# Attention of a graph-network and mixture-of-experts block: which engine splits each block of probabilities, and how many score banks

## The chip, the cores and the metric

The kernel runs on one core of one Trainium2 chip. The metric is the time of one execution on the device in microseconds. Three runs before the change took 2046.13, 2046.87 and 2048.93 us. Engines are named as in the profile: PE is the matrix engine (PEld its weight loads), DVE is VectorE, ACT is ScalarE, POOL is GpSimd, SP the engine that issues most DMAs.

## What is computed

A graph layer (edges gathered, summed per node, a gated update), then a block with three attentions over 1250 rows of width 512, 8 heads of 64, and an MLP. The change touches only the attentions:

```
att = softmax(q @ k.T * HD**-0.5)        # per head; causal in the second
o = att @ v
```

The first is the "spatial" self-attention, the second the "temporal" causal one, the third crosses the two results. All is computed to nearly f32 precision: each f32 operand is split into an f16 high part and an f16 low part (what the high part leaves), and products are made of high and low parts.

## The kernel before, in words

Each head's scores are made transposed, keys on the 125 partitions and up to 500 queries in the free dimension, in **units** of one PSUM bank (`score_units`): 25 units per head in attention 1 and 3, 15 in attention 2. Heads are numbered 0 to 7 and run one after another; within a head every engine walks through steps u = 0, 1, ... in an order written out by hand (the functions `head` of each engine). A unit n, counted over all attentions, goes through four stages:

- `scores` (L922, PE): two or more matmuls into a bank of the ring `S_BANKS` = (0, 1, 7). It runs `AHEAD` = 3 units ahead of the weighing.
- `exps` (ACT). If n is odd: the exponential in f32 to SBUF (L1194) and again in f16 (L1196). If n is even: in f16 to SBUF (L1199) and in f32 back into the bank (L1200).
- the **low part**, exact minus f16. Odd n: GpSimd (L663, `probability_lows`), from SBUF. Even n: VectorE (`prob_low`, L1592), from the bank.
- `weigh` (L950, PE): 12 small matmuls of the high and low parts against the values into an output bank.

A bank is free for the next score when ScalarE has read it (odd n) or when VectorE has made the low (even n); that is the wait ahead of each score. Beside the units PE makes the **maxima** of the next head (L899, from two banks `M_BANKS`), which VectorE reduces (L1600): 25 per head in attention 1 and 3, in steps 2 to 18, and 18 in attention 2, in steps 1 to 8. When all are in, VectorE reduces them once more (L1606), PE turns them (L966), and VectorE makes the shift rows of the next head in two halves (`shifts`, L1612), without which its first score may not start. VectorE's order within a step is: normalise outputs that are due, the low of unit u+1, the maxima of step u, output lows that are due, a half of the shifts. PE's order is: score of unit u+`AHEAD`, maxima, weigh(u), output transposes that are due (L974, into bank 6; ScalarE and VectorE split them at L1205 and L1638), turn.

SP loads the next head's operands by DMA (L496, L498) once the current head's first score is done. GpSimd also prepares 4 chunks of weights per attention in 12 steps (L619, L623, L627), one after every second low until they are used up, from head 1 on. Head 7 has no next head and so no maxima.

## Time and profile before

| what | value |
|---|---|
| median of 3 runs | 2046.87 us |
| profiled execution | 2044.92 us |
| its span | 2042.6 us |
| PE busy | 1738.6 us (85%) |
| DVE busy | 1148.1 us (56%) |
| ACT busy | 939.5 us (46%) |
| POOL busy | 799.1 us (39%) |
| granted clock of PE, mean | 0.941 |

The span runs from the first to the last instruction; the execution's time has some 2 us around it. A share over the whole span averages over stages with different limits, so for this change the stages of attention are read apart: about 796 to 1046, 1202 to 1380 and 1497 to 1749 us. Busy time of PE includes the modelled end of pipelined matmuls.

### The profile page before, as it was taken

How to read it: one execution, taken by the hardware profiler on the slowest of the kernel's cores; microseconds unless marked ns; L12 is line 12 of the kernel's file. 1: busy time of each engine (PE TensorE's matmuls, PEld its weight loads, DVE VectorE, ACT ScalarE, POOL GpSimd, SP SyncE). 2: the span in 40 equal slices, each digit the busy share in tenths (PEclk: the TensorE clock that was granted, in tenths of full speed). 3: DMA queues.
4: the chain of work that ended last, by engine and by line, in shares of the span. 5: the costliest groups of instructions: out<-in, count | busy, mean ns of one | idle time of the engine just before them, and what ended most of it. 6: DMA issues, size and time to landing. Idle time of an engine off the chain costs nothing.

```text
span 2042.6 us, 41718 instructions
## 1 busy us (share of the span) xinstructions
PE 1738.6 (85%) x13975; PEld 1122.3 (55%) x13975; DVE 1148.1 (56%) x1874; ACT 939.5 (46%) x1714; POOL 799.1 (39%) x775
## 2 busy tenths in 40 slices
PE   3699999779995797988898977788888888849998
PEld 2366565435555454666654556664556666525565
DVE  6566565630058446888833366773578887583200
ACT  2233333322110644888764436672268888235400
POOL 5576666431300501544473014334035444594000
PEclk9899999989995698999999989998999999859999
DMA  4576676410001411212111012223111212221000
GB/s 111 153 189 168 159 180 164 98 40 16 21 0 66 162 30 32 51 28 52 48 45 44 19 35 60 64 56 118 43 42 43 50 29 53 91 77 32 0 25 25
DMA packets 79614, 139.02 MB, mean 68 GB/s; under 512 B 31200, under 2 KB 37122, under 8 KB 78712
## 3 DMA queue, kind: packets, MB, share of 16 engines
q1 hardware_dynamic: 40828, 76.68, 15.0%
q0 software_dynamic: 35840, 41.15, 7.8%
q10 hardware_dynamic: 2800, 19.20, 2.5%
q8 instruction: 97, 1.59, 0.3%
q14 instruction: 49, 0.40, 0.1%
HBM read 93.18 MB, written 12.80 MB: 52 GB/s over the span
## 4 chain that ended last, share of the span: by engine, by line
PE 57%; DVE 24%; DMA 5%; issue 5%; ACT 4%; SPq 2%; POOL 1%; DVEq 1%; ACTq 0%; POOLq 0%
PE twin L694 19%; DVE mxs L1600 10%; PE twin L722 6%; PE twin L772 5%; PE twin L922 5%; DVE pages L1592 4%; PE twin L795 4%; PE twin L778 3%; PE twin L899 3%; DMA pages<-pages 3%; PE twin L1008 3%; PE twin L844 2%; PE twin L950 2%; SPq L496 1%; PE twin L828 1%
## 5 line engine op out<-in xcount | busy, mean ns | idle before, releaser
L663 POOL TENSOR_TENSOR pages<-pages 125x500 f16<-125x500 f32 x260 | 290.0, 1115 | 642.6 <-ACT pages L1196 642.2
L694 PE MATMUL twin<-pages,slots 128*128 128x500 f16 (+1 forms) x2304 | 421.9, 346 | 32.3 <-DVE pages L1309 7.5
L922 PE MATMUL twin<-pages 128*125 128x500 f16 (+7 forms) x1312 | 330.0, 350 | 56.8 <-DVE pages L1592 51.0
L1600 DVE TENSOR_REDUCE mxs<-twin 125x1 f32<-125x500 f32 (+2 forms) x544 | 328.1, 640 | 73.6 <-PE twin L899 73.2
L694 PEld LDWEIGHTS twin<-pages,slots 128*128 x2304 | 227.4, 99 | 226.9 <-issue 53.1
L1309 DVE TENSOR_TENSOR pages<-scratch,pages 128x500 f32 (+1 forms) x180 | 131.6, 743 | 251.0 <-ACT pages L1060 244.7
L639 POOL DMA_INDIRECT pages<-proj_d,turns x160 | 198.8, 1243 | 109.6 <-PE twin L778 56.0
L899 PE MATMUL twin<-pages 128*125 128x500 f16 (+3 forms) x624 | 179.9, 351 | 50.6 <-DVE mxs L1600 30.1
L1592 DVE TENSOR_TENSOR pages<-twin,pages 125x500 f16<-125x500 f32 x260 | 171.7, 662 | 77.1 <-ACT twin L1200 76.8
L619 POOL TENSOR_SCALAR stage<-stage 128x512 f32<-128x512 f32 x113 | 85.5, 756 | 303.4 <-DMA stage<-in_spinT 154.1
L1194 ACT ACTIVATE pages<-twin 125x500 f32<-125x500 f32 x260 | 156.3, 601 | 97.0 <-PE twin L922 94.7
L1199 ACT ACTIVATE pages<-twin 125x500 f16<-125x500 f32 x260 | 156.5, 602 | 59.0 <-PE twin L922 56.3
L1126 ACT ACTIVATE pages<-twin 125x1024 f16<-125x1024 f32 x80 | 81.9, 1024 | 205.9 <-PE twin L778 205.9
L922 PEld LDWEIGHTS twin<-pages 128*125 128x125 f16 (+1 forms) x1312 | 134.4, 139 | 76.3 <-DVE pages L1592 53.9
L1200 ACT ACTIVATE twin<-twin 125x500 f32<-125x500 f32 x260 | 157.1, 604 | 0.0
L1196 ACT ACTIVATE pages<-twin 125x500 f16<-125x500 f32 x260 | 155.5, 598 | 0.0
L899 PEld LDWEIGHTS twin<-pages 128*125 128x125 f16 x624 | 82.4, 138 | 131.2 <-DVE mxs L1600 85.6
L1414 DVE SCALAR_TENSOR_TENSOR pages<-twin,pages 125x1024 f16<-125x1024 f32 x80 | 98.0, 1225 | 93.2 <-ACT pages L1126 93.2
L950 PEld LDWEIGHTS twin<-turns,pages 125*128 125x128 f16 x3060 | 128.7, 99 | 38.6 <-POOL pages L663 9.5
L950 PEld LDWEIGHTS twin<-pages 125*128 125x128 f16 x3060 | 131.1, 99 | 26.9 <-issue 2.2
L950 PE MATMUL twin<-turns,pages 125*128 125x65 f16 x3060 | 137.6, 193 | 3.6 <-POOL pages L663 2.6
L950 PE MATMUL twin<-pages 125*128 125x65 f16 x3060 | 139.2, 194 | 0.0
(193 smaller groups left out, 2354.7 us busy)
## 6 DMA issues: line engine op xcount, KB each, us to landing
pages<-pages SPq DMA_DIRECT2D x144, 156.2 KB, 3.0
pages<-in_eaT SPq DMA_DIRECT2D x40, 250.0 KB, 5.3
stage<-in_m1T SPq DMA_DIRECT2D x16, 256.0 KB, 6.0
stage<-in_m2T SPq DMA_DIRECT2D x16, 256.0 KB, 2.7
pages<-pages SPq DMA_DIRECT2D x12, 317.4 KB
turns<-pages SPq DMA_DIRECT2D x12, 317.4 KB
stage<-in_wihT SPq DMA_DIRECT2D x12, 256.0 KB, 3.2
stage<-in_whhT SPq DMA_DIRECT2D x12, 256.0 KB, 2.7
```

Source lines behind the costliest of these rows:

```text
L639: pool.indirect_dma_start(gath[:, slot_, :], None, proj_d, bass.IndirectOffsetOnAxis(ap=srcs[:, n * GE + q:n * GE + q + 1], axis=0)).then_ ...
L663: pool.tensor_tensor(exps16(x, n, w, 1), exps32(x, n, w), exps16(x, n, w, 0), ALU.subtract).then_inc(p_low, 1)
L694: mm = pe.matmul(bank[c][:, 0:w], slot(u)[:, s, k, bass.ds(i * 128, 128)], split(xp)[:, r, k, n0:n0 + w], start=(m == 0), stop=(m == len(t ...
L899: mm = pe.matmul(o, l, r, start=(m == 0), stop=(m == len(todo) - 1), skip_group_check=True)
L922: mm = pe.matmul(o, l, r, start=(m == 0), stop=(m == len(todo) - 1), skip_group_check=True)
L950: mm = pe.matmul(o_, l, r, start=(u in firsts and m == 0), stop=(u in x["ends"] and m == len(todo) - 1), skip_group_check=True)
L1194: act.activation(exps32(x, n, w), b[0:P, 0:w], ACT.Exp, scale=QK_SCALE)
L1196: act.activation(exps16(x, n, w, 0), b[0:P, 0:w], ACT.Exp, scale=QK_SCALE).then_inc(s_exp, 1)
L1199: act.activation(exps16(x, n, w, 0), b[0:P, 0:w], ACT.Exp, scale=QK_SCALE)
L1200: act.activation(b[0:P, 0:w], b[0:P, 0:w], ACT.Exp, scale=QK_SCALE).then_inc(s_exp, 1)
L1592: dve.tensor_tensor(exps16(x, n, w, 1), bank[S_BANKS[n % 3]][0:P, 0:w], exps16(x, n, w, 0), ALU.subtract).then_inc(d_low, 1)
L1600: dve.tensor_reduce(mxs[:, par, t:t + len(pieces), k0 // 500], b[0:P, 0:len(pieces) * w].rearrange("p (a n) -> p a n", a=len(pieces)), AX. ...
```

## The change

Units are no longer dealt by the parity of n but by their place u in the head (`at["by"]`), and there are three kinds:

- `dve`: as an even unit before.
- `low`: as an odd unit before.
- `wide`: ScalarE makes only the f32 exponential to SBUF; GpSimd makes the f16 high part by a copy and then the low part.

In the steps with maxima the kinds go wide, dve, wide, low (causal: wide, low), elsewhere dve, wide, dve. Per head of attention 1 and 3 that makes 12 wide (1, 2, 4, 6, 8, 10, 12, 14, 16, 18, 19, 22), 9 dve (0, 3, 7, 11, 15, 20, 21, 23, 24) and 4 low (5, 9, 13, 17); in attention 2 it makes 6 wide (1, 3, 5, 7, 10, 13), 5 dve (0, 9, 11, 12, 14) and 4 low (2, 4, 6, 8). The ring has four banks (0, 1, 6, 7), output transposes take their turn in it, and scores run four units ahead. The f32 exponentials move to another buffer (`scratch`, 4 slots), the f16 ones have 7 slots. GpSimd's weight steps come at fixed places, two per head in heads 1 to 6.

```diff
-R32, R16 = 3, 5
-AHEAD = 3
+R32, R16 = 4, 7
+AHEAD = 4
...
+            busy = [e for e in range(nu) if at["early"][e]]
+            inner, outer = (("wide", "low") if at["causal"] else ("wide", "dve", "wide", "low")), ("dve", "wide", "dve")
+            at["by"] = [inner[(u - busy[0]) % len(inner)] if busy[0] <= u <= busy[-1] else outer[u % 3] for u in range(nu)]
...
-        S_BANKS, M_BANKS, O_BANKS = (0, 1, 7), (2, 5), (3, 4)
+        S_BANKS, M_BANKS, O_BANKS = (0, 1, 6, 7), (2, 5), (3, 4)
+        NS = len(S_BANKS)
...
+                spare = (11, 12) if x["causal"] else (20, 24)
...
-                        if n % 2:
+                        if BY[n] != "dve":
                             w = sum(piece[2] for piece in x["units"][u][1])
                             pool.wait_ge(s_exp, n + 1 + 3)
+                            if BY[n] == "wide":
+                                pool.wait_ge(s_pv, n - R16 + 1 + R16)
+                                pool.tensor_copy(exps16(x, n, w, 0), exps32(x, n, w)).then_inc(p_high, 1)
+                                pool.wait_ge(p_high, WIDE[n] + 1)
                             pool.tensor_tensor(exps16(x, n, w, 1), exps32(x, n, w), exps16(x, n, w, 0),
                                                ALU.subtract).then_inc(p_low, 1)
-                            if n % 4 == 1 and 0 < h < H - 1 and steps:
-                                steps.pop(0)()
+                        if u in spare and 0 < h < H - 1 and steps:
+                            steps.pop(0)()
...
+                def bank_free(kind, n):
+
+                    was = held(kind, n)
+                    if was and was[0] == "rows":
+                        pe.wait_ge(o_ev, was[1] + 1 + 1)
+                    elif was and BY[was[1]] != "dve":
+                        pe.wait_ge(s_exp, was[1] + 1 + 3)
+                    elif was:
+                        pe.wait_ge(d_low, RANK[was[1]] + 1 + 2)
...
-                    if n % 2:
-                        act.wait_ge(p_low, n // 2 - R32 + 1 + R32)
+                    if BY[n] == "wide":
+                        act.wait_ge(p_low, RANK[n] + 1)
+                        act.activation(exps32(x, n, w), b[0:P, 0:w], ACT.Exp, scale=QK_SCALE).then_inc(s_exp, 1)
+                    elif BY[n] == "low":
+                        act.wait_ge(p_low, RANK[n] + 1)
```

`held(kind, n)` is the use that had the same bank four uses earlier (`score_uses` lists scores and output transposes in PE's order), `RANK` counts units of the same engine, `WIDE` the wide ones.

Three places in the instructions' order. GpSimd, before, in attention 1 from head 0 into head 1 (L663 is the low part, L619 and L623 are weight steps; in brackets what is waited for):

```order
L663 TENSOR_TENSOR pages<-pages 125x500 [waits s_exp] x13
L619 TENSOR_SCALAR stage<-stage 128x512 [waits w_ld1,f_mm]
L663 TENSOR_TENSOR pages<-pages 125x500 [waits s_exp] x2
L623 CAST slots<-stage 128x512 [waits w_sc]
L663 TENSOR_TENSOR pages<-pages 125x500 [waits s_exp] x2
```

The same engine now, from unit 17 of head 1 to its end (L707 is the copy, L709 the low part):

```order
L709 TENSOR_TENSOR pages<-scratch,pages 125x500 [waits s_exp]
L707 CAST pages<-scratch 125x500 [waits s_pv,s_exp]
L709 TENSOR_TENSOR pages<-scratch,pages 125x500 [waits p_high]
L707 CAST pages<-scratch 125x500 [waits s_pv,s_exp]
L709 TENSOR_TENSOR pages<-scratch,pages 125x500 [waits p_high]
L660 TENSOR_SCALAR stage<-stage 128x512 [waits w_ld1,f_mm]
L707 CAST pages<-scratch 125x500 [waits s_pv,s_exp]
L709 TENSOR_TENSOR pages<-scratch,pages 125x500 [waits p_high]
L664 CAST slots<-stage 128x512 [waits w_sc]
```

Every wide unit is two instructions in a row, the second waiting for the first; units 18 and 19 are both wide, and a weight step follows unit 19 and another unit 22.

VectorE, before, in the middle of head 0 of attention 1 (L1592 is the low part, L1600 a reduction of the maxima):

```order
L1592 TENSOR_TENSOR pages<-twin,pages 125x500
L1600 TENSOR_REDUCE mxs<-twin 125x1 x3
L1592 TENSOR_TENSOR pages<-twin,pages 125x500
L1600 TENSOR_REDUCE mxs<-twin 125x1 x3
```

And now (L1648 is the low part, L1656 the reduction):

```order
L1648 TENSOR_TENSOR pages<-twin,pages 125x500
L1656 TENSOR_REDUCE mxs<-twin 125x1 x6
L1648 TENSOR_TENSOR pages<-twin,pages 125x500
```

There is a low after every six reductions instead of every three.

VectorE at the end of the same head, before (L1606 the last reduction, L1612 the halves of the shifts):

```order
L1606 TENSOR_REDUCE mx<-mxs 125x10
L1592 TENSOR_TENSOR pages<-twin,pages 125x500
L1612 SCALAR_TENSOR_TENSOR pages<-twin,blockdiag 10x625 x2
```

And now (L1662, L1648, L1668):

```order
L1662 TENSOR_REDUCE mx<-mxs 125x10
L1648 TENSOR_TENSOR pages<-twin,pages 125x500
L1668 SCALAR_TENSOR_TENSOR pages<-twin,blockdiag 10x625
L1648 TENSOR_TENSOR pages<-twin,pages 125x500
L1668 SCALAR_TENSOR_TENSOR pages<-twin,blockdiag 10x625
```

A low now stands between the halves in every head; before it did so in the odd-numbered ones.

## Rows read from the trace of the kernel before

**Rows 1.** Busy time by stage; us, then each engine's, PE clock, DMA.
```profile
796.13:1021.88 225.75, 200.53 (x2754) 147.88 (x2753) 186.72 (x332) 184.59 (x358) 107.69 (x100) 0.99 0.20 45
1021.88:1046.00 24.12, 23.00 (x364) 16.78 (x362) 10.22 (x19) 23.48 (x49) 14.08 (x13) 1.00 0.01 2
1201.62:1367.34 165.72, 132.47 (x1757) 103.64 (x1755) 118.58 (x248) 104.71 (x218) 64.06 (x65) 0.94 0.26 62
1367.34:1379.60 12.26, 11.40 (x191) 9.43 (x190) 6.29 (x14) 12.26 (x29) 7.25 (x7) 1.00 0.01 1
1496.62:1725.11 228.49, 201.34 (x2768) 148.15 (x2767) 187.07 (x333) 185.38 (x359) 108.36 (x100) 0.99 0.20 46
1725.11:1749.20 24.09, 22.52 (x361) 16.57 (x360) 10.21 (x20) 22.91 (x48) 14.08 (x13) 1.00 0.01 2
```

**Rows 2.** PE's waits: who for whom, us in total, times, longest.
```profile
PE twin L922 <- DVE pages L1592: 51.0, 109, 1.0
PE twin L899 <- DVE mxs L1600: 30.1, 46, 1.3
PE twin L899 <- DMA pages<-pages: 19.6, 15, 2.5
```

**Rows 3.** Order of time, attention 1, even head; start us, us, what.
```profile
934.90 0.64 PE L922 MATMUL twin<-pages 128*125 128x500 f16 x2 [0.32 <-DVE pages L1592]
...
935.79 1.26 DVE L1600 TENSOR_REDUCE mxs<-twin 125x1 f32<-125x500 f32 x2 [0.36 <-PE twin L899]
...
936.97 0.67 DVE L1592 TENSOR_TENSOR pages<-twin,pages 125x500 f16<-125x500 f32 x1
...
937.69 0.64 PE L922 MATMUL twin<-pages 128*125 128x500 f16 x2 [0.32 <-DVE pages L1592]
```

**Rows 4.** Order of time, attention 1, odd head, VectorE.
```profile
901.31 0.67 DVE L1592 TENSOR_TENSOR pages<-twin,pages 125x500 f16<-125x500 f32 x1
...
901.90 1.87 DVE L1600 TENSOR_REDUCE mxs<-twin 125x1 f32<-125x500 f32 x3
...
903.68 0.67 DVE L1592 TENSOR_TENSOR pages<-twin,pages 125x500 f16<-125x500 f32 x1
```

**Rows 5.** GpSimd: subtraction's durations (min/median/max), then weight steps in order.
```profile
L663 POOL TENSOR_TENSOR pages<-pages x256: 657/1133/1140, 795.9 to 1739.3; 125x500 f16<-125x500 f32 x122, 125x250 f16<-125x250 f32 x4, 125x375 f16<-125x375 f32 x2
...
1051.89 0.62 POOL L619 TENSOR_SCALAR stage<-stage 128x512 f32<-128x512 f32 x1
1052.57 0.61 POOL L623 CAST slots<-stage 128x512 f16<-128x512 f32 x1
1053.26 1.15 POOL L627 TENSOR_TENSOR slots<-stage,slots 128x512 f16<-128x512 f32 x1
1054.50 0.62 POOL L619 TENSOR_SCALAR stage<-stage 128x512 f32<-128x512 f32 x1
```

**Rows 6.** Order of time outside attention: VectorE beside a GpSimd pass.
```profile
1061.74 0.68 DVE L1309 TENSOR_TENSOR pages<-scratch,pages 128x500 f32 x1 [2.38 <-ACT pages L1060]
...
1061.84 1.60 POOL L627 TENSOR_TENSOR slots<-stage,slots 128x512 f16<-128x512 f32 x1
```

**Rows 7.** Order of time, shifts at the end of a head.
```profile
919.40 0.80 DVE L1612 SCALAR_TENSOR_TENSOR pages<-twin,blockdiag 10x625 f16<-10x625 f32 x1 [0.36 <-PE twin L966]
...
920.23 0.68 DVE L1592 TENSOR_TENSOR pages<-twin,pages 125x500 f16<-125x500 f32 x1
...
920.94 0.80 DVE L1612 SCALAR_TENSOR_TENSOR pages<-twin,blockdiag 10x625 f16<-10x625 f32 x1
```

**Rows 8.** Order of time, attention 2, heads 1 to 2, PE.
```profile
1249.87 0.61 PE L922 MATMUL twin<-pages 128*125 128x500 f16 x2
...
1250.70 0.61 PE L922 MATMUL twin<-pages 128*125 128x500 f16 x2
...
1253.36 0.27 PE L899 MATMUL twin<-pages 128*125 128x125 f16 x1 [2.05 <-DMA pages<-pages]
...
1254.26 1.07 PE L922 MATMUL twin<-pages 128*125 128x500 f16 x2
```

More of the change, by code:

```diff
@@ L424, in due, with score_uses @@
                     yield before, c
+        def score_uses(x):
+            nu = len(x["units"])
+            order = [(h, h // 2, h % 2) for h in range(H)]
+            uses = [("unit", x["u0"] + u) for u in range(AHEAD)]
+            for h in range(H):
+                for u in range(nu):
+                    if u + AHEAD < nu or h + 1 < H:
+                        uses.append(("unit", x["u0"] + h * nu + u + AHEAD))
+                    for hd, c in pairs_due(x, u, 4, order[h], order[h - 1] if h else None):
+                        uses.append(("rows", x["p0"] + NC * hd[1] + c))
+            for u in range(nu, nu + 6):
+                for hd, c in due(x, u, 4, order[H - 1], None):
+                    uses.append(("rows", x["p0"] + NC * hd[1] + c))
+            return uses
         def head_loop(body):
@@ L1637, in output_low @@
                     dve.wait_ge(o_hi, n + 1)
[L1638 removed]
+                    dve.tensor_tensor(lo, score_bank("rows", n)[:, 0:w], hi, ALU.subtract).then_inc(o_ev, 1)
                 def head(hd, before, after):
```

48 lines of the change are left out of this document (29 added, 19 removed).

## Prediction

> **What bounds the kernel now.** I read the busy time of each engine by stage first, then the waits of PE, then the order of time inside one head, and last the prices of GpSimd's instructions. By stage: attention 1 takes 225.75 us for its first seven heads and 24.12 us for the eighth, attention 2 (causal) 165.72 and 12.26, attention 3 228.49 and 24.09 [rows 1], 680.4 us of the span of 2042.6. Everything outside is untouched. Seven heads are 32.25, 23.67 and 32.64 us each. In attention 1 and 3 no engine is full: of 225.75 us PE is busy 200.5, VectorE 186.7, ScalarE 184.6, GpSimd only 107.7. So the head is set by chains, and GpSimd is the engine with room.
>
> PE's waits name the chains: 51.0 us in 109 pieces for VectorE's low (L1592) before a score (L922), 30.1 for its maxima (L1600) before a maximum's matmul, 19.6 for the DMA of the next head's operands [rows 2]. The first two are one loop. A head has 25 units, so low and maxima fall differently in heads of even and odd number. In an even head a score (934.90) waited for a low; its maximum's matmuls let the two reductions start at 935.79; the next low stands behind them at 936.97 and releases the next score at 937.69: 2.79 us for two units [rows 3]. In an odd head two lows are 2.37 us apart (901.31, 903.68) and three reductions fill what is between [rows 4]: VectorE is full there. So the mean is some 1.29 us per unit, 17 of the 25 units being such (those with maxima). Where a head has no maxima, two scores follow each other in 0.83 us [rows 8].
>
> **The change, engine by engine.**
>
> VectorE: in attention 1 and 3 it has 9 lows of a head instead of 12.5, and only 4 of them (units 3, 7, 11, 15) beside the maxima, where it had 8.5. For four such units it has one low (some 0.59 us, the distance from 901.31 to 901.90) and 25/17 x 4 = 5.9 reductions at some 0.59 (1.78 for three, 901.90 to 903.68): 4.1 us, where rows 4 give 4.74 and rows 3 5.58. It stops being the bound.
>
> ScalarE makes 9 x 2 + 12 + 4 x 2 = 38 exponentials per head instead of 50. It was not full (184.6 of 225.75 us [rows 1]), so this is worth nothing by itself. It also frees a wide unit's bank after one pass.
>
> Banks: four instead of three, but scores also run four ahead instead of three, so a score still waits for the unit it will be weighed with: the distance is what it was. The output transposes now take turns in the same four banks (bank 6 was theirs), and for three scores after one the distance is shorter by one. The fourth bank thus buys time for ScalarE and GpSimd, not for VectorE's low. I put it at nothing alone; what hides it is GpSimd, below.
>
> GpSimd takes the work. A subtraction is 1,133 ns in the median of 256, with 1,140 the longest [rows 5]. The new copy, f32 to f16 of 125 x 500, is not in the attention; the nearest row is the weights' cast of 128 x 512, 0.61 us, so 0.60 for 500. From one instruction to the next, with a wait on its own semaphore between, the chain of weight steps loses 0.07 to 0.08 us (1052.57 and 0.61, then 1053.26) [rows 5]. A wide unit is 0.60 + 0.08 + 1.13 + 0.08 = 1.89 us, a low unit 1.21. Of 25 units 12 are wide and 4 low: 22.7 + 4.8 = 27.5. Two weight steps per head in heads 1 to 6 add twice (0.68 + 0.69 + 1.24)/3 = 1.74 (starts 1051.89, 1052.57, 1053.26 and the pass after it). That makes **29.3 us of GpSimd per head, where it had 15.4**. It was the engine with room, and becomes the bound: in the middle, four units (wide, VectorE, wide, low) take it 2 x 1.89 + 1.21 = 5.0 us, against 5.58 in the even heads and 4.74 in the odd ones. So the even heads gain and the odd ones lose a little there.
>
> What GpSimd idles is set at the head's end. The shifts of the next head (L1612) are two instructions of 0.80 us, 1.54 us apart because a low stands between them [rows 7]. Now units 20 and 21 are both VectorE's, so a low stands between the halves in every head, and the score that needs both comes one step earlier. From the turn of the maxima: 0.3 + 0.8 + 0.6 + 0.8 = 2.5 us, of which PE fills one step of 0.83. PE thus waits some 1.7 us per head there, with the weighing of unit 21 queued behind. From the end of unit 19's low to that of unit 2's low this makes 8.25 us, in which GpSimd has three wide units and two steps, 7.6 us. So it idles 0.65, and a head is **30.0 us**.
>
> Attention 1: 225.75 - 7 x 30.0 = 15.8 us gained. Attention 3: 228.49 - 210 = 18.5.
>
> Attention 2: GpSimd has 6 wide and 4 low units of 15 (one of half width), 15.8 + 1.7 = 17.5 us per head against 23.67: it is no bound. Two terms. The eight units beside the maxima lose four lows on VectorE, 4 x 0.59 = 2.3 us if VectorE sets the pace throughout, 0 if nowhere; I take 1.5, since PE waits for a reduction or a low in most of those steps. And the operands of the next head are asked for when its first score is done, now one step of 0.83 us earlier. A maximum's matmul at 1253.36 had waited 2.05 us for that DMA [rows 8]: the wait covers the step, so 0.8 gained, 0 if the earlier shift eats it. 7 x 2.3 = 16.1 us, bounds 0 and 22.
>
> The eighth heads have no maxima, so VectorE was no bound and GpSimd now is. In attention 1 and 3: eleven wide and four low units between the lows of units 1 and 22 are 20.8 + 4.8 = 25.7, with the first unit and the last three (1.8) less 0.5 of lead 27.0, against 24.1: 2.9 lost, twice. In attention 2: 15.1 against 12.26, 2.9 lost. Together 8.7.
>
> Sum: 15.8 + 18.5 + 16.1 - 8.7 = 41.7 us gained. The profiled execution took 2044.92 us (span 2042.6), 1.95 below the median of 2046.87; from the median the sum gives **2005 us**.
>
> **Where the Trainium skill speaks.** One row stands out: a subtraction of 1.15 us took 1.60 when VectorE's L1309 ran at its start [rows 6]. L1309 reads two operands from SBUF. In the attention VectorE's low reads one from PSUM, and GpSimd's pass keeps its 1,133 ns while VectorE is busy 83% of the time [rows 1, 5]. The Trainium skill (GPSIMD Engine Reference, Key points) says GpSimd shares its SBUF interfaces with VectorE and is held up by instructions in a two-port mode or with two SBUF inputs; by that rule the attention stays free of it, and the trace agrees. The same section speaks against this change: elementwise work is structurally about twice as fast on VectorE. By that figure a subtraction would be 2 x 0.67 = 1.34 us, an estimate from the page; the sum would come out 55 us worse, some 13 us slower than now. The measured 1.13 decides.
>
> **Rivals.**
> (a) Slower: GpSimd's passes cost more than I take. Attention 1 and 3 have 16 x 28 = 448 passes on the path, the last causal head 16 more. The gain of 41.7 is gone at 90 ns more per pass. Rows 6 show 450 ns more where the engines collide; at 180 per pass the time is 2005 + 84 = 2089 us. For it: GpSimd will be busy 97% instead of 48%, and the copy is a new instruction there. Against it: 256 passes with no stretch.
> (b) The bounds add instead of overlapping: the score's wait for VectorE's low has kept its distance, the transposes shorten it, and with a full GpSimd each such wait is lost. Then a head of attention 1 and 3 stays at 32.4 us and only the causal term is left, 16.1 - 8.7 = 7: 2039 us. For it: the ring is as it was. Against it: VectorE has 4.1 us of work in GpSimd's 5.0.
> (c) More than forecast: PE's pauses of over 2 us cost clock too. After the one at 1253.36 two score matmuls took 1.07 us where they had taken 0.61 [rows 8], and attention 2 has a granted clock of 0.94, that is 12% of it at the half of the two levels, up to 10 us. With that and with no idle on GpSimd (14 x 0.65 = 9 us): 1986 us. Against it: PE's new wait at the shifts.
>
> **How the numbers follow.** Forecast 0.62 (1992 to 2022: 1.0 us either way on 14 heads, the causal bounds), (c) 0.12, (b) 0.17, (a) 0.09. The range takes in (b) but not (a), and (c): 1985 to 2037. A measurement tells 0.2%, 4 us, from no change. Slower by more is (a) nearly whole, 0.08. Within it lie the edges of (a) and (b), 0.05. Faster is 0.87.
>
> **What would show it.** GpSimd busy some 28 us of every head of attention 1 and 3, and PE's long waits there moved from VectorE's low to GpSimd's subtraction; the copy at 0.60 us and the subtraction still at 1.13; heads of even and odd number alike at 30.0 us; a wait of 1.7 us for the shifts in each head; the eighth heads at 27 and 15 us; the wait for the DMA shorter in attention 2. Wrong would be: a copy over 0.7 us, heads above 32 us, or GpSimd idle over 3 us per head.

## The result, and the profile after

The changed kernel takes 2028.62 us in the median of nine runs (2024.56 to 2037.19); the kernel before, in the same session, 2047.12 us (nine runs, 2040.28 to 2053.15). The ratio is 0.9916, with a 95% interval of 0.9897 to 0.9936: faster by 0.84%. The direction was right and the time lies in the range (1985 to 2037), but of the forecast gain of 41.7 us less than half came: 18.5 us between the medians, 19.8 between the spans of the profiled executions (2042.6 and 2022.8).

The page of after, first the busy time of each engine, then five groups by line (busy time and mean ns of one, then the engine's idle time before them and what ended most of it):

```profile
PE 1725.3 (85%) x13975; PEld 1118.3 (55%) x13975; DVE 1109.2 (55%) x1798; ACT 829.4 (41%) x1474; POOL 1016.2 (50%) x1091
...
L709 POOL TENSOR_TENSOR pages<-scratch,pages 125x500 f16<-125x500 f32 x336 | 373.8, 1122 | 28.3 <-ACT pages L1252 9.0
L975 PE MATMUL twin<-pages 128*125 128x500 f16 (+7 forms) x1312 | 327.4, 349 | 55.2 <-DVE pages L1668 35.8
L1656 DVE TENSOR_REDUCE mxs<-twin 125x1 f32<-125x500 f32 (+2 forms) x544 | 327.2, 640 | 86.3 <-PE twin L945 85.4
...
L707 POOL CAST pages<-scratch 125x500 f16<-125x500 f32 x240 | 143.8, 599 | 377.3 <-ACT scratch L1247 376.9
...
L1648 DVE TENSOR_TENSOR pages<-twin,pages 125x500 f16<-125x500 f32 (+2 forms) x184 | 118.8, 655 | 46.0 <-ACT twin L1256 45.1
```

GpSimd's work is there as priced: the copy (L707) takes 599 ns (forecast 600), the subtraction (L709) 1122 (forecast 1133). PE's wait before a score (L975) is still 55.2 us; only its releaser is new. The lines map as follows: L975 scores, L1003 weighing, L945 matmuls of the maxima, L1656 their reductions, L1648 VectorE's low, L1668 the shifts, L1694 VectorE's half of an output low, L1027 output transposes.

Busy time by stage, to be read against [rows 1]; the columns are the same (us, then each engine's, PE's clock, DMA):

```profile
796.94:1015.91 218.97, 196.59 (x2745) 145.84 (x2744) 175.81 (x308) 145.06 (x274) 180.66 (x207) 0.98 0.20 46
1015.91:1041.00 25.09, 20.90 (x335) 14.51 (x333) 6.64 (x15) 18.09 (x36) 24.05 (x28) 1.00 0.01 2
1199.01:1356.60 157.59, 127.76 (x1757) 101.99 (x1756) 110.59 (x231) 86.05 (x177) 108.85 (x125) 0.97 0.27 65
1356.60:1371.00 14.40, 12.50 (x218) 10.37 (x217) 4.59 (x11) 9.65 (x20) 13.56 (x17) 0.99 0.01 1
1484.83:1703.07 218.24, 196.21 (x2754) 145.97 (x2753) 176.03 (x308) 145.50 (x275) 181.28 (x208) 0.99 0.21 48
1703.07:1729.00 25.93, 21.72 (x359) 15.29 (x358) 7.41 (x15) 18.56 (x36) 24.82 (x30) 1.00 0.01 3
```

The first seven heads take 31.28, 22.5 and 31.18 us each (forecast 30.0, 21.4, 30.0; before 32.25, 23.67, 32.64). Against [rows 1] that is 6.8, 8.1 and 10.3 us gained, 25.2 in all; the span gained 19.8, so the eighth heads cost some 5.4. In attention 1 GpSimd is busy 180.66 of 218.97 us: 25.8 of a head's 31.28, not nearly all of it. In the eighth heads it is busy 24.05 of 25.09 us: there it is the bound, as forecast.

PE's waits, to be read against [rows 2]:

```profile
PE twin L975 <- DVE pages L1668: 35.8, 24, 1.8
PE twin L945 <- DVE mxs L1656: 29.9, 54, 1.1
PE twin L975 <- DVE pages L1648: 18.8, 35, 1.3
...
PE twin L945 <- DMA pages<-pages: 9.8, 11, 1.5
...
PE twin L1003 <- POOL pages L709: 9.3, 16, 0.9
```

The wait for VectorE's low fell from 51.0 to 18.8 us, that for the operands' DMA from 19.6 to 9.8. In their place stands the wait for the shifts, 35.8 us, where before it was 5.4 (same view; one step later, PE waited at that place for a low). The wait for GpSimd, which was to become the main one, is 9.3.

**Where in a head.** The forecast said that a score's wait for VectorE's low costs nothing because GpSimd hides it. Attention 1, head 4 (even), in order of time (start us, us, engine, line, what, and in brackets the idle time before it and its releaser):

```profile
926.47 1.93 DVE L1656 TENSOR_REDUCE mxs<-twin 125x1 f32<-125x500 f32 x3 [0.58 <-PE twin L945]
...
928.31 0.41 DVE L1694 TENSOR_TENSOR pages<-twin,pages 128x250 f16<-128x250 f32 x1
...
928.63 0.67 DVE L1648 TENSOR_TENSOR pages<-twin,pages 125x500 f16<-125x500 f32 x1
...
929.36 0.64 PE L975 MATMUL twin<-pages 128*125 128x500 f16 x2 [1.31 <-DVE pages L1648]
```

Output transposes in step 3 have taken a place in the ring. So the score issued in step 6, of unit 10, takes the bank of unit 7 and not of unit 6. Unit 7 is VectorE's, and its low stands in step 6 too, behind the maxima of step 5 and half an output low. PE waits 1.31 us, and this step is 2.75 us long. In odd heads the same happens in step 14, where PE waits 0.53 us and the step is 2.42 us long:

```profile
907.01 0.67 DVE L1648 TENSOR_TENSOR pages<-twin,pages 125x500 f16<-125x500 f32 x1
...
907.74 0.64 PE L975 MATMUL twin<-pages 128*125 128x500 f16 x2 [0.53 <-DVE pages L1648]
```

The score in step 14 is that of unit 18; with the transposes of step 13 in the ring it takes the bank of unit 15, whose low VectorE makes in that same step.

Is it in GpSimd's shadow? The chain of waits through this stretch (924 to 935 us), its shares by line, has no piece on GpSimd at all, nor has the one through six heads of attention 1 (819.9 to 1010.5 us):

```profile
by line: DVE mxs L1656 35.1%; PE twin L975 22.0%; PE twin L1003 14.5%; PE twin L945 13.8%; DVE pages L1648 10.8%; DVE pages L1694 3.0%; PE twin L1027 2.2%; issue 0.8%
```

The end of the same head, VectorE and PE, then GpSimd:

```profile
946.73 0.80 DVE L1668 SCALAR_TENSOR_TENSOR pages<-twin,blockdiag 10x625 f16<-10x625 f32 x1
...
947.56 0.68 DVE L1648 TENSOR_TENSOR pages<-twin,pages 125x500 f16<-125x500 f32 x1
...
948.27 0.80 DVE L1668 SCALAR_TENSOR_TENSOR pages<-twin,blockdiag 10x625 f16<-10x625 f32 x1
...
949.18 0.61 PE L975 MATMUL twin<-pages 128*125 128x500 f16 x2 [1.40 <-DVE pages L1668]
```

```profile
951.45 0.60 POOL L707 CAST pages<-scratch 125x500 f16<-125x500 f32 x1 [3.83 <-ACT scratch L1247]
952.14 1.13 POOL L709 TENSOR_TENSOR pages<-scratch,pages 125x500 f16<-125x500 f32 x1
953.22 0.60 POOL L707 CAST pages<-scratch 125x500 f16<-125x500 f32 x1
```

PE's wait for the shifts is 1.40 us, with another 0.31 for a low a step earlier: the 1.7 of the forecast. But GpSimd idles 3.83 us there (3.2 to 4.0 at the other ends of attention 1's heads) where the forecast had 0.65. Its next wide unit (unit 1 of the next head) can only start when PE has made that head's first two scores and ScalarE has read them. The last two rows also give a smaller price: a wide unit takes 1.77 us from start to start (951.45 to 953.22), not 1.89.

### The profile page after: what moved, and what is told of

Read it like the earlier page. It is cut to its first block, busy times and chain, and to the rows that moved or that the text cites. A ratio compares the mean times of both kernels' runs of the same rounds, so it can differ in the third digit from the quotient of the medians.

```text
span 2022.8 us, 41958 instructions
## 1 busy us (share of the span) xinstructions
PE 1725.3 (85%) x13975; PEld 1118.3 (55%) x13975; DVE 1109.2 (55%) x1798; ACT 829.4 (41%) x1474; POOL 1016.2 (50%) x1091
## 4 chain that ended last, share of the span: by engine, by line
PE 66%; DVE 17%; DMA 5%; issue 4%; POOL 3%; ACT 2%; SPq 1%; DVEq 1%; ACTq 0%; POOLq 0%
PE twin L740 20%; PE twin L975 7%; PE twin L768 6%; DVE mxs L1656 6%; PE twin L1003 5%; PE twin L818 5%; PE twin L945 4%; PE twin L841 4%; PE twin L824 3%; PE twin L1061 3%; PE twin L890 3%; POOL pages L709 2%; DMA pages<-pages 2%; DVE pages L1648 2%; DVE pages L1668 2%
## 5 line engine op out<-in xcount | busy, mean ns | idle before, releaser
L740 PE MATMUL twin<-pages,slots 128*128 128x500 f16 (+1 forms) x2304 | 420.9, 346 | 33.8 <-issue 7.2
L709 POOL TENSOR_TENSOR pages<-scratch,pages 125x500 f16<-125x500 f32 x336 | 373.8, 1122 | 28.3 <-ACT pages L1252 9.0
L975 PE MATMUL twin<-pages 128*125 128x500 f16 (+7 forms) x1312 | 327.4, 349 | 55.2 <-DVE pages L1668 35.8
L1656 DVE TENSOR_REDUCE mxs<-twin 125x1 f32<-125x500 f32 (+2 forms) x544 | 327.2, 640 | 86.3 <-PE twin L945 85.4
L707 POOL CAST pages<-scratch 125x500 f16<-125x500 f32 x240 | 143.8, 599 | 377.3 <-ACT scratch L1247 376.9
L660 POOL TENSOR_SCALAR stage<-stage 128x512 f32<-128x512 f32 x113 | 81.0, 717 | 304.0 <-DMA stage<-in_spinT 154.3
L945 PE MATMUL twin<-pages 128*125 128x500 f16 (+3 forms) x624 | 178.7, 346 | 40.3 <-DVE mxs L1656 29.9
L975 PEld LDWEIGHTS twin<-pages 128*125 128x125 f16 (+1 forms) x1312 | 135.5, 140 | 68.6 <-issue 41.4
L1255 ACT ACTIVATE pages<-twin 125x500 f16<-125x500 f32 (+2 forms) x184 | 105.6, 574 | 128.2 <-PE twin L975 128.0
L1247 ACT ACTIVATE scratch<-twin 125x500 f32<-125x500 f32 x240 | 141.4, 590 | 35.7 <-PE twin L975 29.2
L1003 PEld LDWEIGHTS twin<-turns,pages 125*128 125x128 f16 x3060 | 128.5, 100 | 47.5 <-POOL pages L709 19.6
L1003 PEld LDWEIGHTS twin<-pages 125*128 125x128 f16 x3060 | 131.7, 99 | 31.2 <-issue 3.0
L1003 PE MATMUL twin<-turns,pages 125*128 125x65 f16 x3060 | 138.9, 195 | 10.3 <-POOL pages L709 9.3
L1648 DVE TENSOR_TENSOR pages<-twin,pages 125x500 f16<-125x500 f32 (+2 forms) x184 | 118.8, 655 | 46.0 <-ACT twin L1256 45.1
L945 PEld LDWEIGHTS twin<-pages 128*125 128x125 f16 x624 | 79.8, 135 | 113.6 <-DVE mxs L1656 80.2
L668 POOL TENSOR_TENSOR slots<-stage,slots 128x512 f16<-128x512 f32 x105 | 136.2, 1298 | 8.1
L1003 PE MATMUL twin<-pages 125*128 125x65 f16 x3060 | 138.8, 194 | 0.1
```

The costliest lines, as they stand in the source:

```text
L668: pool.tensor_tensor(lo, raw, hi, ALU.subtract).then_inc(w_split, 1)
L707: pool.tensor_copy(exps16(x, n, w, 0), exps32(x, n, w)).then_inc(p_high, 1)
L709: pool.tensor_tensor(exps16(x, n, w, 1), exps32(x, n, w), exps16(x, n, w, 0), ALU.subtract).then_inc(p_low, 1)
L740: mm = pe.matmul(bank[c][:, 0:w], slot(u)[:, s, k, bass.ds(i * 128, 128)], split(xp)[:, r, k, n0:n0 + w], start=(m == 0), stop=(m == len(t ...
L945: mm = pe.matmul(o, l, r, start=(m == 0), stop=(m == len(todo) - 1), skip_group_check=True)
L975: mm = pe.matmul(o, l, r, start=(m == 0), stop=(m == len(todo) - 1), skip_group_check=True)
```

## How the experiments were set

Two theories were put against each other. **Theory A**: the pace is set by PE and VectorE, that is by where VectorE's lows and shifts stand in its queue and which ring place they free; GpSimd has slack. **Theory B**: GpSimd sets the pace, as the prediction had it, and what it loses at a head's end is lost.

To compare heads exactly I take the start of VectorE's last reduction of the maxima (L1606 before, L1662 after), once per head. Six periods between them divided by six give the head; the **tail** is from the last of them (in head 6) to the start of the last weighing matmul, so that it holds the eighth head and the end of head 6. All from the profiled execution of each kernel, us:

| kernel | head, attention 1 / 2 / 3 | tail, attention 1 / 2 / 3 | ratio to before, 95% |
|---|---|---|---|
| before | 32.09 / 23.69 / 32.39 | 30.7 / 19.8 / 30.7 | 1 |
| after | 31.77 / 22.58 / 31.37 | 32.6 / 22.2 / 32.6 | 0.9916 (0.9897 to 0.9936) |
| e1 deal only | 30.36 / 23.46 / 30.32 | 35.0 / 23.4 / 33.8 | 0.9911 (0.9892 to 0.9930) |
| e2 banks only | 34.09 / 23.25 / 34.16 | 29.7 / 18.9 / 29.7 | 1.0083 (1.0064 to 1.0101) |
| e3 low two ahead | 30.04 / 22.41 / 29.99 | 31.8 / 21.3 / 33.2 | 0.9820 (0.9800 to 0.9841) |
| e4 shifts earlier | 31.88 / 22.20 / 31.70 | 33.1 / 21.4 / 34.5 | 0.9913 (0.9896 to 0.9931) |
| e5 last head plain | 31.47 / 22.47 / 31.74 | 29.3 / 19.5 / 29.3 | 0.9868 (0.9844 to 0.9893) |
| e6 copy twice | 38.04 / 22.59 / 37.91 | 44.5 / 25.4 / 44.7 | 1.0451 (1.0425 to 1.0477) |
| e8 low two ahead, shifts together | 29.90 / 21.23 / 30.03 | 33.1 / 20.5 / 31.8 | 0.9765 (0.9743 to 0.9787) |
| e9 as e3, three banks | 30.22 / 23.66 / 30.33 | 33.0 / 22.2 / 33.9 | 0.9870 (0.9850 to 0.9891) |
| e13 as e3, old dealing and banks | 30.88 / 23.30 / 31.42 | 30.0 / 19.1 / 30.0 | 0.9898 (0.9874 to 0.9922) |
| e14 fewer copies | 31.42 / 22.49 / 31.82 | 31.3 / 22.1 / 30.3 | 0.9906 (0.9878 to 0.9935) |
| e12 all three | 30.07 / 21.30 / 29.96 | 26.9 / 18.4 / 26.9 | 0.9714 (0.9688 to 0.9740) |
| e15 all three, fewer copies | 30.00 / 21.67 / 29.96 | 26.9 / 18.4 / 26.9 | 0.9744 (0.9717 to 0.9771) |

There is one profile per kernel: e5 and after run the same program up to head 7 and differ by 0.3 to 0.4 us per head in attention 1 and 3, so differences below that say nothing. The runs e2 and e13, which take the old dealing back, keep the changed kernel's buffers and its new places for GpSimd's weight steps.

## The experiments

**The two halves of the change.** e1 keeps the dealing and takes the banks back: three score banks, scores three ahead, transposes in bank 6.

```diff
-AHEAD = 4
+AHEAD = 3
-        S_BANKS, M_BANKS, O_BANKS = (0, 1, 6, 7), (2, 5), (3, 4)
+        S_BANKS, M_BANKS, O_BANKS = (0, 1, 7), (2, 5), (3, 4)
-            return bank[S_BANKS[USE[kind, n] % NS]]
+            return bank[6] if kind == "rows" else bank[S_BANKS[n % NS]]
-            k = USE[kind, n]
-            return USES[k - NS] if k >= NS else None
+            back = 1 if kind == "rows" else NS
+            return (kind, n - back) if n >= back else None
```

> The new dealing with the old banks: three score banks, scores three ahead, output transposes in their own bank 6. Theory A (what the changed kernel lost of the forecast went into VectorE's lows that release score banks: 1.2 to 1.4 us per head at the three scores after an output transpose, where the ring of shared banks leaves the distance one unit shorter, and into the first score of the next head, which now waits some 1.4 us more for the shifts because it comes one step earlier): both reasons are gone here, so the stalls of 1.3 us at units 6 and 14 go away and the wait for the shifts falls from 2.4 to about 1.5 us a head; the time is 2015 to 2030 us, as good as the changed kernel or better. Theory B (GpSimd sets the pace of 31.2 us per head and four banks are needed to keep it fed): fewer banks feed it worse, 2035 us or more.

Measured: 2026.99 us, 0.9911. Six heads of attention 1, of attention 2 and of attention 3 in e1, then the same three stretches in after (between last reductions of the maxima; columns as above):

```profile
818.93:1001.06 182.13, 170.30 (x2379) 124.30 (x2379) 151.57 (x267) 128.34 (x238) 155.83 (x179) 1.00 0.21 49
1207.00:1347.77 140.77, 110.93 (x1520) 88.46 (x1519) 95.66 (x202) 75.31 (x153) 93.63 (x108) 0.96 0.26 62
1513.06:1694.95 181.89, 170.07 (x2380) 124.57 (x2379) 151.57 (x268) 128.34 (x238) 155.80 (x179) 1.00 0.22 50
```

```profile
819.86:1010.47 190.61, 170.69 (x2388) 127.12 (x2385) 151.98 (x267) 125.42 (x238) 156.48 (x181) 0.98 0.20 47
1213.53:1348.98 135.45, 109.51 (x1520) 87.49 (x1519) 95.80 (x202) 74.22 (x153) 94.14 (x108) 0.97 0.27 65
1508.91:1697.12 188.21, 168.95 (x2379) 125.92 (x2376) 151.96 (x267) 125.34 (x238) 156.09 (x180) 0.99 0.21 48
```

The total is the same, the parts are not. With the old banks a head of attention 1 and 3 takes 30.3 us, near the forecast's 30.0. The four shared banks put 1.4 and 1.1 us per head on that and take 0.9 off in attention 2. Counted over all seven heads, from the first weighing matmul of head 0 to that of head 7, e1 takes 212.5, 165.5 and 214.8 us, after 220.2, 158.3 and 218.9. So the ring costs 7.7 and 4.0 us in attention 1 and 3; it saves 7.2 us in attention 2 and, by the table, 4.7 us in the tails, and that is why the totals are alike.

PE's waits before a score in e1 are 29.4 us for the low (L1648) and 5.3 us for the shifts (L1668); in after they are 18.8 and 35.8. The steps of an even head of attention 1 (head 4), from the first weight load of one group of weighing matmuls to that of the next, us, show where. The first number is the last step of head 3, then come steps 1 to 9, and behind the dots five steps from step 19 on; in e1 read on from the same unit:

```
after  .82  .82 1.34  .83 1.48 1.03 2.75 1.03 1.26 1.03 ...  .83 1.76 2.28  .82  .83
e1     .82  .85 1.76  .84 1.47 1.04 1.26 1.37 1.30 1.04 ... 1.28 1.31 1.54  .73 1.24
```

At the stalled score (step 6) after loses 1.1 us (2.75 + 1.03 + 1.26 + 1.03 against 1.26 + 1.37 + 1.30 + 1.04), at the shifts, which are now needed a step earlier, 0.4 (6.52 against 6.10), and in the first four steps it gains 0.5. In an odd head (head 3, read in the same way) it is 0.7 and 0.4 lost and 0.7 gained. That is 1.0 us in one head and 0.4 in the other; most of the rest of the 1.4 us goes with lower clock (last section).

e2 keeps the banks and takes the dealing back; the units are dealt by the parity of n.

```diff
+        BY = ["low" if n % 2 else "dve" for n in range(len(BY))]
```

> The new banks with the old dealing: four score banks shared with the output transposes, scores four ahead, but units dealt by the parity of n (odd: low, even: dve), no wide unit; GpSimd's weight steps at the new fixed places. Theory A (a score still waits for the same unit's low, so the fourth bank by itself does nothing for VectorE's loop of 2.79 us for two units, and the transposes shorten the distance): no gain, 2040 to 2060 us. Theory B (the fourth bank and the earlier scores carry the gain, the dealing only moves work to GpSimd): most of the gain is here, 2025 to 2035 us.

Measured: 2061.36 us, 1.0083: slower than before. PE's waits in e2 (the inserted line shifts the numbers by one: L976 scores, L1649 the low, L1669 the shifts), against 51.0 and 5.4 before:

```profile
PE twin L976 <- DVE pages L1649: 60.6, 111, 1.6
...
PE twin L976 <- DVE pages L1669: 19.6, 12, 1.8
```

A head of attention 1 is 34.1 us instead of 32.1. The ring with the transposes in it costs wherever the next place is a unit of VectorE's; its steps of 2.47 and 3.12 us are steps 14 and 16 of odd heads, one of 2.58 is step 5 of even heads. Attention 2 and the tails gain a little (23.25 us a head for 23.69, tails 0.9 to 1.0 us shorter), but in all the banks alone lose 0.8%.

**The order of VectorE's queue.** e3 leaves dealing and banks and makes the low of unit u + 2 in step u instead of u + 1, so ahead of one more step's maxima.

```diff
-                        if u + 1 < nu:
-                            prob_low(h, par, u + 1)
+                        if u + 2 < nu:
+                            prob_low(h, par, u + 2)
...
-                            prob_low(after[0], after[2], 0)
+                            prob_low(after[0], after[2], u + 2 - nu)
...
+                prob_low(0, 0, 1)
```

> The changed kernel with VectorE making the low of unit u+2 in step u instead of that of u+1, so that a score bank is released one step earlier; nothing is added or left out. Theory A (the stalls of PE at units 6 and 14 are waits for that low): they vanish, 1.3 us in each of 14 heads and as much again in half the heads of attention 2, and the low between the halves of the shifts moves ahead of them, 0.6 us more per head: 2028 - 18 - 5 - 10 = 1995 to 2008 us, until GpSimd is the bound at 29.3 us of work per head. Theory B (GpSimd is already the bound at 31.2 us per head): the stalls are only filled by waits for GpSimd, 2024 to 2030 us.

Measured: 2008.38 us, 0.9820. The low of unit 7 and the score of unit 10 in e3's head 4, to be read against 928.63 and 929.36 above:

```profile
922.81 0.67 DVE L1648 TENSOR_TENSOR pages<-twin,pages 125x500 f16<-125x500 f32 x1
...
923.53 0.64 PE L975 MATMUL twin<-pages 128*125 128x500 f16 x2 [0.32 <-DVE pages L1648]
```

The low now stands ahead of one step's maxima, and the score waits 0.32 us for it where it waited 1.31. PE's waits of a score for L1648 fall from 18.8 to 1.9 us, the three steps at the shifts from 0.83 + 1.76 + 2.28 to 0.83 + 1.36 + 1.97 us, and the head is 30.0 us. So these waits were on the path, and the place of the low in VectorE's queue was worth 1.7 and 1.4 us per head.

The wait for the shifts is not gone. At the same head's end in e3:

```profile
941.29 1.52 DVE L1668 SCALAR_TENSOR_TENSOR pages<-twin,blockdiag 10x625 f16<-10x625 f32 x2
...
942.91 0.61 PE L975 MATMUL twin<-pages 128*125 128x500 f16 x2 [1.09 <-issue]
```

The score starts 0.1 us behind the end of the second half. The profile names no releaser ("issue"), so this wait is missing from the rows for L1668; it is 28.6 us in 21 waits in e3, one for each head's end.

e13 makes the same move with the old dealing and the old banks, so nearly in the kernel before:

> Dealing and banks as in the kernel before (odd: low, even: dve; three score banks, scores three ahead, transposes in bank 6), with VectorE's low two units ahead and GpSimd's weight steps at the new places. It asks whether the old loop (2.79 us for two units in every other head) was the order of VectorE's queue alone. Theory A: the loop opens, since the score's bank is released ahead of the maxima it waited behind, and even heads fall from 32.6 to 31 us or less, but VectorE keeps 12.5 lows per head and stays full (2.37 us for two units): 2025 to 2040 us. Rival: the order was all, the dealing is not needed: below 2020 us. Or the order is worth nothing without the dealing: 2045 us or more.

Measured: 2025.40 us, 0.9898, no different from the whole change (0.9916). The even heads' loop of [rows 3] is broken by moving one instruction: heads fall from 32.1 to 30.9 and from 32.4 to 31.4, while GpSimd still does its old share. In attention 1 it is the periods of 32.8 us that fall to 30.6; those of 31.1 us stay at 31.0.

e9 is e3 with the three banks of e1:

> The new dealing with the old banks (three score banks, scores three ahead, transposes in bank 6) and VectorE's low two units ahead. Theory A: the release of a bank no longer hangs on VectorE's queue, so three banks do as well as four, and the shifts have a step more: 2000 to 2010 us. If instead the fourth bank is needed once VectorE is out of the way (ScalarE and GpSimd must be fed further ahead): 2015 to 2027 us.

Measured: 2019.62 us, 0.9870, against 0.9820 of e3. Once VectorE's queue is in order the fourth bank and the fourth unit of lead are worth some 10 us. What differs between e13 and e9 is then the dealing alone, with VectorE's queue in order in both: it takes 0.7 and 1.1 us off a head of attention 1 and 3, puts 3.0, 3.1 and 3.9 us on the tails, and leaves 0.9870 against 0.9898, with overlapping intervals. PE's wait for the next head's operands in e9, which is 8.8 us in e3:

```profile
PE twin L945 <- DMA pages<-pages: 20.4, 13, 2.8
```

The heads of attention 1 and 3 are alike in e3 and e9 (30.0 and 30.2); those of attention 2 are 22.4 and 23.7. So the worth of the bank and the unit of lead is mainly the request for the operands one step earlier: the forecast's 0.8 us per head, and somewhat more (the tails give 2.8 us). No run moves the request alone.

**The end of a head.** e4 packs the maxima into steps up to nu - 8 and puts their last reduction, the turn and the shifts one step earlier.

```diff
+            last = nu - 8
+            at["early"] = [list(range(nm * (u - first) // (last + 1 - first), nm * (u + 1 - first) // (last + 1 - first)))
+                           if first <= u <= last else [] for u in range(nu)]
...
-                        if after and u in (nu - 6, nu - 5):
-                            shifts(after[0], after[2], u - (nu - 6))
+                        if after and u in (nu - 7, nu - 6):
+                            shifts(after[0], after[2], u - (nu - 7))
```

> The changed kernel with the maxima of the next head done one step earlier (packed into 16 steps instead of 17, 7 instead of 8 in attention 2) and the turn and both halves of the shifts one step earlier; the dealing is kept. Theory A (the first score of the next head waits some 2 us for the shifts because it comes a step earlier than before): the wait falls by a step of 0.83 us in 21 heads, and with it some drops of PE's clock: 2028 - 17 = 2008 to 2016 us, less what the denser maxima cost. Theory B (GpSimd is the bound, the wait for the shifts lies in its shadow): 2024 to 2032 us.

Measured: 2028.61 us, 0.9913: no gain. The three steps at the shifts fell from 0.83 + 1.76 + 2.28 to 0.93 + 1.82 + 1.49 us, 0.6 less. But the same 25 maxima in one step less gave it back: the 18 steps ahead of these take 24.1 us in the mean of heads 1 to 6 of attention 1 and 3, in after 22.8. In PE's waits the one for the shifts fell from 35.8 to 5.3 us, and the ones for the low (18.8 in after) and the reductions (29.9 in after) took its place. In e4 (all lines three on: L978 scores, L948 maxima, L1651 the low, L1659 the reductions):

```profile
PE twin L978 <- DVE pages L1651: 44.1, 58, 1.7
PE twin L948 <- DVE mxs L1659: 34.0, 74, 1.1
```

e8 is e3 with both halves of the shifts in one step, so that no low stands between them.

```diff
-                        if after and u in (nu - 6, nu - 5):
-                            shifts(after[0], after[2], u - (nu - 6))
+                        if after and u == nu - 6:
+                            for half in range(2):
+                                shifts(after[0], after[2], half)
```

> The kernel with the low two units ahead, and both halves of the shifts in one step (nu - 6) with no low between them. Theory A: the first score of the next head comes some 0.6 us earlier in 21 heads, 0 to 13 us less than with the low two ahead alone (0.982 of the kernel before): 1996 to 2006 us. Theory C (with the stalls gone GpSimd's 29.3 us of work bind the heads of attention 1 and 3, 29.9 us each): only attention 2 gains, 2003 to 2008 us.

Measured: 1998.02 us, 0.9765. The six heads of attention 2 in e8:

```profile
1202.60:1329.96 127.36, 105.00 (x1520) 84.31 (x1519) 94.45 (x201) 73.46 (x153) 94.41 (x108) 1.00 0.29 69
```

The gain over e3 is in attention 2 (134.5 to 127.4 us). In attention 1 and 3 there is none: with the lows two ahead the low between the halves had moved away by itself (in e3 the two halves follow each other at once, 1.52 us for both). This is also the forecast's 21.4 us for a head of attention 2, reached by another way than the one it gave.

**GpSimd's work.** e6 makes every copy twice, which leaves the result as it is and adds 0.67 us to each of 240 wide units.

```diff
+                                pool.wait_ge(p_high, 2 * WIDE[n] + 1)
+                                pool.tensor_copy(exps16(x, n, w, 0), exps32(x, n, w)).then_inc(p_high, 1)
+                                pool.wait_ge(p_high, 2 * WIDE[n] + 2)
```

> The changed kernel with every copy of a wide unit made twice by GpSimd, the second after the first: 0.68 us more of GpSimd's work per wide unit, 240 units, 163 us in all. Theory B (GpSimd sets the pace of the heads): nearly all of it shows in attention 1 and 3, 192 units x 0.68 = 130 us more, and the time is 2140 to 2180 us. Theory A (VectorE's lows ahead of the score banks and the shifts set it; GpSimd idles about 5.5 of 31.2 us in each head): the idle takes up to 5.5 of the 8.2 us per head, the rest shows: 16 x 3 to 4 = 50 to 65 us plus 5 in attention 2, 2080 to 2095 us.

Measured: 2139.24 us, 1.0451. The 240 second copies are some 160 us, and 111 of them show. That is far more than the 2080 to 2095 us that theory A expected, and 1 us short of theory B's 2140 to 2180. PE's largest wait in e6 (L1005 weighing, L711 the subtraction), and GpSimd at the end of head 2:

```profile
PE twin L1005 <- POOL pages L711: 94.5, 93, 1.6
```

```profile
909.94 0.60 POOL L707 CAST pages<-scratch 125x500 f16<-125x500 f32 x1 [2.62 <-ACT scratch L1249]
```

A head of attention 1 has 8.0 us more work on GpSimd (12 x 0.67) and becomes 6.3 longer; in attention 2, where GpSimd has room, nothing (22.59 against 22.58). So in after GpSimd had 1.7 us of usable slack per head (1.5 in attention 3), not the 5.5 that its busy time suggests: most of its idle time at the head's end can't be used, because its work stays behind the scores that follow the shifts. In e6 GpSimd is the bound, and it still idles 1.7 to 4.1 us there. Take the 8.0 us off e6's head of 38.0 and 30.0 are left, an estimate of the head that GpSimd alone would set in after. The run by itself can't tell the theories apart: it puts GpSimd's bound 1.7 us below the head as it is, and e14 tests the other side.

e14 takes work off instead: of four units beside the maxima in attention 1 and 3 one is wide, not two.

```diff
-... (("wide", "low") if at["causal"] else ("wide", "dve", "wide", "low")), ("dve", "wide", "dve")
+... (("wide", "low") if at["causal"] else ("wide", "dve", "low", "low")), ("dve", "wide", "dve")
```

> The changed kernel with every second wide unit among those beside the maxima of attention 1 and 3 made low (ScalarE makes the f16 part again): 4 copies of GpSimd less per head, 2.6 us of its 27 to 29. Theory B (GpSimd sets the pace of the changed kernel): 14 x 2.6 = 36 us less, 1992 us. Theory A (VectorE's lows and the shifts set it): no change, 2024 to 2032 us, or a little more since a low unit holds its bank for two passes of ScalarE instead of one.

Measured: 2026.58 us, 0.9906, no different from after. GpSimd's copies fell from 240 to 176 (38 us less busy), and its subtractions only idle longer (54.8 us before them, in after 28.3):

```profile
L709 POOL TENSOR_TENSOR pages<-scratch,pages 125x500 f16<-125x500 f32 x336 | 374.4, 1124 | 54.8 <-ACT pages L1252 37.7
```

Its tails are 1.3 and 2.4 us shorter in attention 1 and 3; its heads are 0.35 us shorter in attention 1 and 0.45 longer in attention 3, together nothing. Theory B falls with this: in the changed kernel GpSimd does not set the pace of the first seven heads.

**The eighth heads.** e5 deals them by the outer pattern alone (dve, wide, dve), since they have no maxima.

```diff
-            BY += at["by"] * H
+            BY += at["by"] * (H - 1) + [outer[u % 3] for u in range(len(at["by"]))]
```

> The changed kernel with the last head of each attention (which has no maxima) dealt dve, wide, dve throughout, 8 wide units instead of 12 and no low. If GpSimd bounds those heads (27.4 and 26.9 us from the first weighing to the last in attention 1 and 3, 14.8 in attention 2), they fall to PE's pace, some 22 to 24 and 12 us: 3 + 3 + 2 = 8 us less, about 2020 us. If they are bound by something else, nothing: 2028 us.

Measured: 2016.69 us, 0.9868. The tails fall by 3.3, 2.7 and 3.3 us, the steps of the eighth head to 0.82 us. The tails also give the loss that the change made there: 1.9, 2.4 and 2.0 us against before, 6.3 where the forecast had 8.7. (A tail holds the end of head 6 too; the 5.4 us above are what is left of the span.)

**All together.** e12 is e8 with e5's last heads; e15 adds e14's dealing.

> Low two units ahead, both halves of the shifts in one step, and the last heads dealt dve, wide, dve. The terms were 0.9765 of the kernel before for the first two and 12 us for the last; they lie in different heads and should add: 1998 - 12 = 1986 us, 0.970 to 0.972 of the kernel before.

> The kernel with all three, with every second wide unit beside the maxima of attention 1 and 3 made low as well. Heads there take 29.8 us. If GpSimd's work (27 us or so) binds them once VectorE's lows are out of the way: 14 x 1 to 2.6 = 14 to 36 us less, 1955 to 1972 us. If VectorE's maxima do (PE waits for them 33 us, and for GpSimd hardly at all): no change, 1984 to 1990 us.

Measured: e12 1988.29 us, 0.9714 (0.9688 to 0.9740), 2.0% below after and the fastest of all; e15 1992.85 us, 0.9744, no better. Six heads of attention 1 and the eighth in e12:

```profile
820.18:1000.61 180.43, 166.65 (x2376) 124.79 (x2376) 149.98 (x268) 124.69 (x238) 155.91 (x180) 1.00 0.21 49
```

```profile
1004.91:1026.00 21.09, 19.91 (x349) 16.26 (x348) 12.60 (x23) 20.26 (x41) 13.87 (x17) 1.00 0.01 3
```

PE is busy 166.65 of 180.43 us at the full clock (92%), and its main wait is the one for the reductions (33.5 us), then the one at the shifts (22.8 us in 21 waits, again without a named releaser). In the chain of waits through these six heads the reductions have 27.8%, and GpSimd has nothing. Taking copies off GpSimd gives nothing here either, so the heads of 30.0 us are set by PE and VectorE, the reductions of the maxima first, and not by GpSimd alone. e12 is the version to keep. That e3, e8 and e12 land on the forecast's 30.0 us is thus no proof of its sum; nor is it chance alone, since e6 puts GpSimd's own bound there too.

## Why the prediction was right in direction and too large

**Right.** The even heads' loop of [rows 3] is gone, and heads of even and odd number are alike in attention 3 (six periods: 30.6 to 31.9 us, before 31.2 to 33.8); in attention 1 two periods with a lower clock stand out (last section). The copy at 0.60 and the subtraction at 1.12 us, with no stretch although VectorE is busy 80% of attention 1: rival (a) had no ground. The wait of 1.7 us for the shifts is there in size. GpSimd bounds the eighth heads. The operands asked a step earlier: the first two steps and the wait for the DMA in attention 2, 0.9 us per head between e1 and after, where 0.8 was forecast.

**Step that failed, first: "The fourth bank ... I put it at nothing alone; what hides it is GpSimd."** e1 against after shows what the ring costs: 1.4 and 1.1 us in each head of attention 1 and 3 behind the first, 11.7 us over all 14 heads (some 3 of them clock, in attention 1). e3 gets 1.7 and 1.4 us back by the place of VectorE's low alone. The text had the mechanism in its hand (for three scores after transposes the distance is shorter by one) and priced it by an average: VectorE has 4.1 us of work in GpSimd's 5.0. A wait is not made of averages. The one score that meets the one low in the wrong step waits 1.31 us, and the chain of waits through that stretch has no GpSimd in it. This is rival (b)'s mechanism, at some half of its price. (The text says that its range takes (b) in; (b)'s own 2039 us lies 2 us outside it.) That the whole ring came out at nothing after all (0.9911 without it, 0.9916 with it) is luck: what it lost here it won in attention 2 and the tails.

**Second: GpSimd as the bound, idle 0.65 us per head.** Its work is 27.5 us per head with 1.77 for a wide unit (12 x 1.77 + 4 x 1.13 + 1.74), not 29.3, and its idle time is 31.3 - 27.5 = 3.8 us, by the rows of the head's end 3.83 in one piece; idle over 3 us per head was the forecast's own sign of being wrong. The forecast counted three wide units and two steps to fill the pause of 8.25 us; the first of the wide units behind the shifts can't be there before the scores are. So the work was 1.8 us too large and the idle time at a head's end too small, and as a bound the two errors cancel: e6 puts GpSimd's own head at 30.0 us too. But PE and VectorE need 31.3 us, so that bound is not reached, and e14 shows that a further cut of GpSimd's work moves nothing.

**Third: attention 2.** Forecast 16.1 us for seven heads (1.5 for VectorE's relief and 0.8 for the operands each); measured 8.1. The operands' part came. The relief did not: e1, which has it alone, makes heads of 23.46 where before had 23.69. In e1 steps 11 and 12, at the shifts, take 4.1 and 4.2 us together where they took 3.0 and 2.9 before, since units 11 and 12 are both VectorE's and a low stands between the halves. In after step 11 alone is 2.70 us in even heads and 2.43 in odd ones, and in odd heads one more score stands behind a low (step 8, 3.18 us, before 2.2). Both places in attention 2, head 5:

```profile
1324.22 0.65 PE L975 MATMUL twin<-pages 128*125 128x250 f16 x4 [0.81 <-DVE pages L1648]
...
1329.98 0.61 PE L975 MATMUL twin<-pages 128*125 128x500 f16 x2 [1.39 <-DVE pages L1668]
```

e3 takes the first of these two waits away (step 8 is 2.23 us), e8 shortens the second (step 11 is 2.0 to 2.2 us, in e3 2.9 to 3.0), and the head is 21.2 us.

**Terms side by side** (first seven heads of each attention, then the eighth): forecast 15.8 + 16.1 + 18.5 - 8.7 = 41.7; measured 6.8 + 8.1 + 10.3 - 5.4 = 19.8. Of the 9.0 and 8.2 us missing in attention 1 and 3 the ring's cost by e1 against after is 7.7 and 4.0. It is less than seven times 1.4 and 1.1, because head 0 is shorter with the ring (29.6 and 30.6 us, in e1 30.4 and 32.9, there with a granted clock of 0.94 and 0.87 against 1.00 and 0.98). No run isolates the other 1.3 and 4.2 us; e1 itself has 212.5 and 214.8 us there where the forecast had 210.

## What to carry to other kernels

Before crediting a new buffer, list for each use which use it follows and where the releasing instruction stands in its own engine's program: a lead that grows with the ring leaves the distance as it was, a second kind of user shortens it, and the one place where it falls behind a long instruction decides, not the mean load. Moving one instruction up in a queue (e13, 0.9898) was worth as much here as the whole change (0.9916), and it is the cheaper thing to try first. An engine's idle time counts as slack only where its next work is already allowed to start; and a part of the loop without the load for which a division of work was made (here the eighth heads) wants a division of its own.

## What the hardware showed besides

**A lower clock behind some of the pauses.** At the ends of three of the fourteen first heads of attention 1 and 3 in after (heads 1 and 5 of attention 1, head 2 of attention 3) the steps after the shifts take 1.54 us instead of 0.82. In head 5 of attention 1:

```profile
980.81 0.61 PE L975 MATMUL twin<-pages 128*125 128x500 f16 x2 [1.40 <-DVE pages L1668]
...
981.78 1.07 PE L975 MATMUL twin<-pages 128*125 128x500 f16 x2
...
983.32 1.07 PE L975 MATMUL twin<-pages 128*125 128x500 f16 x2
```

The two matmuls take 1.07 us instead of 0.61, and the stretch from 979.5 to 984.5 us has a granted clock of 0.69, part of it at the lower of the two levels (1.2 of 2.4 GHz). PE had waited 0.31 and 1.40 us just before. In head 4 the same waits were followed by the full clock; what decides between them was not tried. In e1, e3, e8 and e12, whose pauses are shorter or fewer, the six-head stretches of attention 1 and 3 have a granted clock of 1.00 where after has 0.98 and 0.99, so part of what the ring costs is clock. In attention 1 the two periods with such steps are 32.91 us each, the other four 30.6 to 31.6: some 3 of the 8.5 us between e1 and after in those six heads.

**GpSimd beside VectorE.** The subtraction takes 1122 ns on GpSimd and VectorE's low, which does the same from PSUM, 655 ns in the page of after (L1648): 1.7 times. The Trainium skill (GPSIMD Engine Reference, Key points) says that elementwise work is about twice as fast on VectorE; the trace has less than that, and at twice the time (1.31 us) the work of a head would be 16 x 0.19 = 3.0 us more, an estimate from the page, more than the slack of 1.7 us that e6 found there.
